# First adapter stack written by ScalarE, an earlier expert-factor split, opening products of ones, and padded rows

**Trace summary.** One profiled execution on the slowest core, in us unless ns is written; L12 is line 12 of the kernel. 1 busy time (PEld: TensorE's weight loads), 2 busy tenths in 40 slices (PEclk: granted clock), 3 DMA queues, 4 the chain that ended last, 5 costly groups with the idle time before them and its releaser, 6 DMA issues.

```text
span 706.0 us, 9245 instructions
## 1 busy us (share of the span) xinstructions
PE 689.2 (98%) x3360; PEld 602.7 (85%) x3360; DVE 412.1 (58%) x664; ACT 219.8 (31%) x391; POOL 259.9 (37%) x214
## 2 busy tenths in 40 slices
PE   6999999899999999999999999999899999999997
PEld 6999999687888787888899999997678887878886
DVE  6555576378845376652573753683887336746413
ACT  6434334243222033220514244252442302422200
POOL 0462113034683050393124322020647524207820
PEclk9999999999999999999999999999999999999999
DMA  8254766993669936257832744799827896545633
GB/s 332 86 166 161 248 204 228 346 369 129 206 212 312 314 110 210 78 157 246 305 125 76 260 152 155 239 330 306 341 91 239 272 323 200 152 147 146 195 107 120
DMA packets 74595, 148.13 MB, mean 210 GB/s; under 512 B 7604, under 2 KB 38452, under 8 KB 74550
## 3 DMA queue, kind: packets, MB, share of 16 engines
q1 hardware_dynamic: 70998, 139.01, 59.3%
q10 hardware_dynamic: 2016, 6.42, 2.7%
q0 software_dynamic: 1536, 2.10, 1.0%
HBM read 98.42 MB, written 47.32 MB: 206 GB/s over the span
## 4 chain that ended last, share of the span: by engine, by line
PE 84%; DMA 5%; DVE 5%; SPq 4%; issue 1%; ACT 1%
PE ps L460 26%; PE ps L461 26%; PE ps L462 26%; PE ps L535 3%; PE ps L584 2%; DMA x_raw<-in_xT 2%; DMA x_raw<-x_scratch 2%; DVE f_hl L899 2%; DVE x_hl L899 2%; SPq L339 1%; SPq L346 1%; DMA form_scratch<-f_hl 1%; PE ps L556 1%; DVE lb_hl L899 1%; SPq L304 1%
## 5 line engine op out<-in xcount | busy, mean ns | idle before, releaser
L460 PE MATMUL ps<-x_hl,a_hl 128*128 128x512 f32 x448 | 176.8, 395 | 1.3 <-ACT u L812 1.3
L462 PE MATMUL ps<-x_hl,a_hl 128*128 128x512 f32 x448 | 175.0, 391 | 0.0
L461 PE MATMUL ps<-x_hl,a_hl 128*128 128x512 f32 x448 | 175.0, 391 | 0.0
L460 PE MATMUL ps<-e_hl,w_hl 128*128 128x388 f32 (+1 forms) x432 | 147.2, 341 | 5.9 <-DVE e_hl L899 5.9
L461 PE MATMUL ps<-e_hl,w_hl 128*128 128x388 f32 (+1 forms) x432 | 146.7, 340 | 0.0
L462 PE MATMUL ps<-e_hl,w_hl 128*128 128x388 f32 (+1 forms) x432 | 146.6, 339 | 0.0
L460 PEld LDWEIGHTS ps<-x_hl,a_hl 128*128 128x128 f32 x448 | 84.6, 189 | 18.8 <-ACT u L812 1.5
L462 PEld LDWEIGHTS ps<-x_hl,a_hl 128*128 128x128 f32 x448 | 84.5, 189 | 18.0
L461 PEld LDWEIGHTS ps<-x_hl,a_hl 128*128 128x128 f32 x448 | 84.6, 189 | 17.3
L460 PEld LDWEIGHTS ps<-e_hl,w_hl 128*128 128x128 f32 x432 | 81.6, 189 | 6.0 <-DVE w_hl L899 5.9
L461 PEld LDWEIGHTS ps<-e_hl,w_hl 128*128 128x128 f32 x432 | 81.7, 189 | 0.0
(11 more groups left out here) (111 smaller groups left out, 955.8 us busy)
## 6 DMA issues: line engine op xcount, KB each, us to landing
a_hl<-form_scratch SPq DMA_DIRECT2D x112, 512.0 KB, 4.4
form_scratch<-f_hl SPq DMA_DIRECT2D x56, 512.0 KB, 7.1
e_raw<-in_ext SPq DMA_DIRECT2D x12, 580.0 KB, 8.4
w_raw<-in_w ACTq DMA_DIRECT2D x12, 512.0 KB, 3.4
x_raw<-in_xT SPq DMA_DIRECT2D x6, 1024.0 KB, 8.0
x_raw<-x_scratch SPq DMA_DIRECT2D x6, 1024.0 KB, 6.9
x_scratch<-x_raw SPq DMA_DIRECT2D x16, 256.0 KB, 2.8
out_T<-x_raw SPq DMA_DIRECT2D x16, 256.0 KB, 2.8
```

The lines of the kernel that those rows point to most:

```text
L460: nc.tensor.matmul(dst, w_hi, m_hi, start=start, stop=False, skip_group_check=again)
L461: nc.tensor.matmul(dst, w_hi, m_lo, start=False, stop=False, skip_group_check=again)
L462: return nc.tensor.matmul(dst, w_lo, m_hi, start=False, stop=stop, skip_group_check=again)
```

**Timings so far.**

| what | value |
|---|---|
| median of 3 runs | 707.36 us (707.25 to 708.08) |
| profiled execution: its own time, its span | 707.65 us, 706.0 us |
| TensorE busy | 689.2 us, 98% of the span |
| VectorE, ScalarE, GpSimd busy | 412.1, 219.8, 259.9 us |
| first matmul | 5.93 us; matmuls of 388 and 384 columns start 0.32 to 0.33 us apart up to 9.29 us, 0.18 us behind it |
| layer 0, first matmul behind the first `logits`: granted TensorE clock | 0.85 (141 to 143 us), 0.50 (143 to 145), 0.79 (145 to 147), 1.00 (147 to 150) |
| products of 512 columns at the full clock | 40 starts from 151.70 to 160.78 us, 0.227 us apart |
| DMA, 124 to 132 and 150 to 155 us | busy share 1.07 and 1.04 of 16 engines |

**Reference program.**

```python
def cond(x, W, b, A, B, scale, ids):          # per batch one adapter
    low = einsum('bsi,bri->bsr', x, A[ids])
    return x @ W.T + b + scale[ids] * einsum('bsr,bor->bso', low, B[ids])
def ffn(x, W, b, Wr, A, B):
    p, i = top_k(softmax(x @ Wr.T), 2)
    w = sum(one_hot(i, 8) * (p / p.sum())[..., None], axis=1)
    return x @ W.T + b + 2.0 * einsum('ter,eor,te->to', einsum('td,erd->ter', x, A), B, w)
x = x + ffn(cond(x, ...0), ...0)
x = x + ffn(cond(x, ...1), ...1)
```

**Modification.** Four parts. ScalarE, and no longer DMA, writes the first chunk's `stack` and `rlog` of each layer (for `s` = 0), in two steps with a semaphore each. The split of the experts' factor `lb_hl` moves ahead of the routing on ScalarE and VectorE, and two of ScalarE's copies of W1 move ahead of its split of block B12. TensorE begins with nine products of ones, whose result is overwritten. The rows of `e_hl` are padded from 1160 to 1168 columns and those of `px_hl` from 136 to 144, and the three column ranges of the fold go from 388, 388, 384 to 400, 400, 360.

```diff
-OBW = -(-EXT // (4 * NOB)) * 4
+OBW = -(-EXT // (16 * NOB)) * 16
+E_PITCH, HX_PITCH = (-(-n // 16) * 16 for n in (EXT, HX))
-        e_hl = place("e_hl", [P, KT, 2, EXT], f32r, x_at)
+        e_hl = place("e_hl", [P, KT, 2, E_PITCH], f32r, x_at)
-        px_hl = place("px_hl", [P, KT, 2, HX], f32r)
+        px_hl = place("px_hl", [P, KT, 2, HX_PITCH], f32r)
...
# sync: the DMAs of the first stack go, those of the second stay
-                first_stack(l, 0)
                 load_ring(l, 0, 4)
                 load_x(l, 0, B12)
-                first_stack(l, 1)
+                first_stack(l)
...
# tensor
-                pe.wait_ge(d_stack[tb], 64 * (g + 1))
+                if tb:
+                    pe.wait_ge(d_stack[1], 64 * (g + 1))
+                elif g % SUPER:
+                    pe.wait_ge(d_stack[0], 64 * (l + 1))
+                else:
+                    pe.wait_ge(S["stack_in"], l + 1)
...
+            pe.wait_ge(S["warm_ones"], 1)
+            for _ in range(9):
+                nc.tensor.matmul(ps[:, H_BANK, :], hg_hl[:, 0, 0, 0:P], hg_hl[:, 0, 0, :], start=True, stop=True)
...
                     pe.wait_ge(S["lb_lo"], l + 1)
+                    pe.wait_ge(S["stack_out"], l + 1)
...
# scalar
+            def first_stack(l):
+                act.wait_ge(S["bw_lo"], NOB * (l + 1))
+                act.wait_ge(S["bwr_done"], l + 1)
+                if l:
+                    act.wait_ge(S["pe_logit"], NCH * l)
+                    act.wait_ge(S["pe_out"], 16 * SUPER * l)
+                nc.scalar.copy(rlog[0][0:LOW, :], bwr[0:LOW, :])
+                for cols, done in ((slice(D, D + ER), "stack_in"), (slice(0, D), "stack_out")):
+                    for i, hl in enumerate((0, 1, 0)):
+                        ins = nc.scalar.copy(stack[0][i * LOW:(i + 1) * LOW, cols], bw_st[0:LOW, hl, cols].bitcast(f32))
+                    ins.then_inc(S[done], 1)
...
+                    if s == 0:
+                        first_stack(l)
+                        act.wait_ge(S["d_lb"], 16 * (l + 1))
+                        nc.scalar.copy(lb_hl[:, 0, :], lb_raw[:, 1, :]).then_inc(S["lb_hi"], 1)
                     inner(g, 0)
                     top_exp(g, 0)
                     if s == 0:
+                        keep_w1(l, g, 0)
+                        keep_w1(l, g, 1)
                         x_split(l, g, B12)
-                        keep_w1(l, g, 0)
-                    for m in range(1, KH):
+                    for m in range(1 if s else 2, KH):
                         keep_w1(l, g, m)
                     hg_split(g, 0)
                     x_split(l, g, B22)
-                    if s == 0:
-                        act.wait_ge(S["d_lb"], 16 * (l + 1))
-                        nc.scalar.copy(lb_hl[:, 0, :], lb_raw[:, 1, :]).then_inc(S["lb_hi"], 1)
...
# vector
+            nc.vector.memset(hg_hl[:, 0, 0, :].bitcast(f32), 1.0).then_inc(S["warm_ones"], 1)
...
                     adapters(l, g, 0, True)
                     if s:
                         x_split(g, B12)
+                    else:
+                        dve.wait_ge(S["lb_hi"], l + 1)
+                        sub(lb_hl[:, 1, :], lb_raw[:, 1, :], lb_hl[:, 0, :].bitcast(f32)).then_inc(S["lb_lo"], 1)
                     routing(g, 0)
...
                     x_split(g, B22)
-                    if s == 0:
-                        dve.wait_ge(S["lb_hi"], l + 1)
-                        sub(lb_hl[:, 1, :], lb_raw[:, 1, :], lb_hl[:, 0, :].bitcast(f32)).then_inc(S["lb_lo"], 1)
```

More of the change, by code:

```diff
@@ L94, in fused_layers @@
             "p_copied px_hi px_lo form_sum form_hi form_lo "
-            "bw_hi bw_lo bwr_done bias_done bias_r_done router_cols ones_done mul_done "
+            "bw_hi bw_lo bwr_done bias_done bias_r_done stack_in stack_out warm_ones router_cols ones_done mul_done "
             "pe_unit pe_brow pe_bias pe_s pe_hx pe_h pe_logit pe_gate pe_m pe_out "
@@ L140, in fused_layers @@
         w0_raw = place("w0_raw", [P, 2, 2, D], f32, w0_at)
-        E_TILE = 2 * EXT * 4
+        E_TILE = 2 * E_PITCH * 4
         assert x_at + KT * E_TILE <= w0_at
-        e_hl = place("e_hl", [P, KT, 2, EXT], f32r, x_at)
-        e_raw = place("e_raw", [P, KT, 2, EXT], f32, x_at)
+        e_hl = place("e_hl", [P, KT, 2, E_PITCH], f32r, x_at)
+        e_raw = place("e_raw", [P, KT, 2, E_PITCH], f32, x_at)
         ring_at = at[0]
@@ L246, in load_e @@
             def load_e(l, k):
-                sp.dma_start(e_raw[:, k, 1, :], ext[l, k * P:(k + 1) * P, :]).then_inc(d_e[k], 16)
+                sp.dma_start(e_raw[:, k, 1, 0:EXT], ext[l, k * P:(k + 1) * P, :]).then_inc(d_e[k], 16)
             def load_first(l):
@@ L340, in load_ring @@
                              forms[l, j, :, m, :, :].rearrange("p k n -> p (k n)")).then_inc(d_ring[n % NM], 16)
-            def first_stack(l, tb):
-                rows = slice(tb * LOW, (tb + 1) * LOW)
+            def first_stack(l):
+                tb, rows = 1, slice(LOW, 2 * LOW)
                 for i, hl in enumerate((0, 1, 0)):
@@ L666, in e_split @@
                 act.wait_ge(d_e[k], 16 * (l + 1))
-                nc.scalar.copy(e_hl[:, k, 0, :], e_raw[:, k, 1, :]).then_inc(S["e_hi"], 1)
+                nc.scalar.copy(e_hl[:, k, 0, 0:EXT], e_raw[:, k, 1, 0:EXT]).then_inc(S["e_hi"], 1)
             def first(l):
@@ L715, in p_evac @@
                 act.wait_ge(S["p_copied"], KT * NOB * l + (r + 1) * NOB)
-                nc.scalar.copy(px_hl[:, k_of(r), 0, :], p_raw[:, pair % 2, half, D:EXT]).then_inc(S["px_hi"], 1)
+                nc.scalar.copy(px_hl[:, k_of(r), 0, 0:HX], p_raw[:, pair % 2, half, D:EXT]).then_inc(S["px_hi"], 1)
             def form_split(l, pair):
@@ L807, in keep_w1 @@
                     act.wait_ge(S["d_bw"], 32 * (l + 1))
-                    for tb in range(2):
-                        act.wait_ge(d_stack[tb], 64 * (g + 1))
+                    act.wait_ge(S["stack_out"], l + 1)
+                    act.wait_ge(d_stack[1], 64 * (g + 1))
                 if g:
@@ L911, in e_split @@
                 dve.wait_ge(S["e_hi"], (KT - 2) * l + i - 1)
-                sub(e_hl[:, k, 1, :], e_raw[:, k, 1, :], e_hl[:, k, 0, :].bitcast(f32)).then_inc(S["e_lo"], 1)
+                sub(e_hl[:, k, 1, 0:EXT], e_raw[:, k, 1, 0:EXT], e_hl[:, k, 0, 0:EXT].bitcast(f32)).then_inc(S["e_lo"], 1)
             def first(l):
@@ L954, in acc_row @@
                         dve.wait_ge(S["acc_done"], KT * l + k)
-                    ins = nc.vector.scalar_tensor_tensor(acc[:], e_hl[:, k, hl, :].bitcast(f32), b0_sb[:, k:k + 1],
+                    ins = nc.vector.scalar_tensor_tensor(acc[:], e_hl[:, k, hl, 0:EXT].bitcast(f32), b0_sb[:, k:k + 1],
                                                          acc[:], op0=ALU.mult, op1=ALU.add)
@@ L960, in px_split @@
                 dve.wait_ge(S["px_hi"], KT * l + r + 1)
-                sub(px_hl[:, k_of(r), 1, :], p_raw[:, r // 2 % 2, r % 2, D:EXT],
-                    px_hl[:, k_of(r), 0, :].bitcast(f32)).then_inc(S["px_lo"], 1)
+                sub(px_hl[:, k_of(r), 1, 0:HX], p_raw[:, r // 2 % 2, r % 2, D:EXT],
+                    px_hl[:, k_of(r), 0, 0:HX].bitcast(f32)).then_inc(S["px_lo"], 1)
             def form_split(l, pair):
@@ L1241, in make_t3 @@
                     pool.wait_ge(S["d_bw"], 32 * (l + 1))
-                    for tb in range(2):
-                        pool.wait_ge(d_stack[tb], 64 * (g + 1))
+                    pool.wait_ge(S["stack_out"], l + 1)
+                    pool.wait_ge(d_stack[1], 64 * (g + 1))
                     pool.wait_ge(S["form_lo"], NM * KH * (l + 1))
```

**Predicted.** TensorE was taken to bound the kernel; 4.7 us (waits and clock) + 1.2 (start) + 2.5 (fold) + 0.5 (router factors) = 8.9 us gained, giving 698.5 us, range 692.5 to 703.5 us.

**Outcome.** The kernel now needs 1.3% less time.

| | before | after |
|---|---|---|
| median | 708.08 us (707.25 to 710.39, 5 runs) | 698.85 us (697.64 to 700.53, 5 runs) |
| ratio | | 0.9866, 95% interval 0.9849 to 0.9884 |
| profiled execution: its own time, its span | 707.65 us, 706.0 us | 700.53 us, 698.8 us |
| TensorE busy | 689.2 us | 692.1 us, nine matmuls more |

What follows compares the result with a forecast made beforehand.

Steps and rivals of the forecast that it cites:

- the largest term: Waits and half clock before the second chunk's logits: about 4.7 us kept over both layers.
- two others: Full clock early at the kernel's start, 1.2 us, and padded rows in the fold, 2.5 us.
- The waits and the clock behind them: First logits, experts' factor, W1 copies: 7.1 us of TensorE waits plus 1.8 us half clock, 8.9 us removed there.
- Each layer keeps 2 to 2.6 us, the rest returns as a wait at the second chunk's logits: Block B22 lands only 1.5 to 2 us sooner, so about 4.7 of 8.9 us stays over both layers.
- The start, 1.2 us: Opening products run while TensorE waits for data; full clock at about 6 us, not 9.29, gives 1.2 us.
- The fold, 2.5 us: Fold matmuls take 176 ns, not 171.5; if unaligned rows cost the surplus, about 5 us is lost; 2.5 us counted.
- The router factors, 0.5 us: Aligned router factors were counted as a gain of 0.5 us.
- The way to no gain: Returning wait halves clock at second chunk's logits; 360-column matmuls no shorter than 384, 400 longer (about 3 us lost): 708 us.

**Why the prediction was right, and which of its terms were not.**

698.5 us was predicted and 698.85 us measured, 9.2 us below the kernel before. The main place of the gain was right, but that the number fits so well is luck: the largest term came out twice as large as forecast, two others came out far too small, and half clock that nobody had forecast took back some of the rest.

**The main cause.** ScalarE, and no longer DMA, writes the first adapter stack. TensorE then does not wait for that DMA, and block B22, which is loaded behind it, lands sooner. Put alone onto the kernel before, this took it from 707.75 to 702.83 us (ratio 0.9927, 0.9898 to 0.9956); with the stack put back to DMA, the changed kernel took 705.49 us of 707.75. The early split of the experts' factor takes away the wait that this uncovers. With the stack's move alone TensorE waited 2.0 us for the factor; with both moves, and nothing else, it waited for nothing behind the start of the program, and the kernel took 700.96 us against 707.10 us (ratio 0.9904, 0.9870 to 0.9939). The stretch from W1 to the second chunk's routers, which holds all the waits, went from 32.6 and 31.7 us in the two layers to 27.6 and 27.2 us. By the medians the factor's move adds 1.2 us to the 4.9 us of the stack's, which the two intervals do not tell from nothing; that the wait is gone is what shows it.

**The rest of the gain.** The two moves alone give 6.1 of the 9.2 us. The changed kernel without the early copies of W1 took 697.30 us on the same chip, 3.7 us less than the two moves alone. Some 1.6 us of that are the padding, the column ranges and the ones, by the two executions at a mean clock of 1.0 (698.79 and 697.21 us). The other 2 us go with the clock: of the two moves alone, three of five executions had a mean clock of 0.995, of the other kernel none of four. Whether the ones or the padding have a part in that was not tried.

**The waits and the clock behind them, 8.9 us at their place: right.** The prediction added 3.6 us at the first logits, 2.2 us for the factor, 1.3 us for ScalarE's copies of W1 and 1.8 us of half clock (the granted clock from 141 to 147 us makes it 1.7 us). With the two moves the stretch that holds them became 9.6 us shorter, in the changed kernel some 10 us.

**"Each layer keeps 2 to 2.6 us, the rest returns as a wait at the second chunk's logits": wrong, and the step that failed.** It took the chain from block B22's landing to those logits to be fixed but for 1.5 to 2 us of DMA. In the kernel with both moves the operand of those logits was ready 39.0 us behind W1's start, and 44.1 us before: 5.1 us sooner. So the logits still had 0.6 us of slack, and nothing came back; in the changed kernel they waited 0.6 us, in layer 1 alone. One term was too small and one was missing:

- The DMA. B22 landed 16.0 us behind W1's start with both moves and 19.5 us before, 3.5 us sooner and not 1.5 to 2. In the kernel before, the 16 DMA engines were fully busy from 134.5 to 139.5 us but moved 235 GB/s; the kernel with both moves had 385 GB/s from 134.5 to 139 us, as fully busy (first and second line; the last two numbers of each are the busy share of the DMA engines and GB/s). The kernel before had a second such stretch behind it, 205 GB/s from 142 to 144 us. The kernel with both moves, which still has the second chunk's stack by DMA, had one alone, 232 GB/s from 139 to 141 us.

```profile
134.50:139.50 5.00, 4.34 (x20) 3.26 (x18) 0.00 (x0) 0.00 (x0) 0.00 (x0) 1.00 1.04 235
...
134.50:139.00 4.50, 4.50 (x22) 3.72 (x21) 1.23 (x1) 2.80 (x3) 0.00 (x0) 1.00 1.04 385
```

- The way from B22's landing to the operand, which was 24.6 us before and 23.0 us with both moves. GpSimd's sums for T2 (`c`) are in it, and ScalarE and VectorE split each of them as it comes. In the kernel before, the four sums took 7.37 us, with VectorE's split of the factor beside them; with both moves they took 6.39 us. Here are the sums and the split before, and the sums with both moves:

```profile
159.10 7.37 POOL L1258 TENSOR_TENSOR c<-w,x_raw 128x512 f32<-128x512 f32 x4
159.61 2.31 DVE L899 TENSOR_TENSOR lb_hl<-lb_raw,lb_hl 128x1024 fp32r<-128x1024 f32 x1
...
156.31 6.39 POOL L1277 TENSOR_TENSOR c<-w,x_raw 128x512 f32<-128x512 f32 x4
```

Moved ahead of the routing, the same subtraction takes 1.23 us and not 2.31 us, with GpSimd idle and at a time when VectorE waited anyway. The other 0.6 us lie in VectorE's subtraction that makes the operand, 1.30 us before and 0.70 us with both moves; its reason stays open. With the stack's move alone the four sums took 7.36 us again, and the way from B22's landing to the operand was 25.0 us, so the factor's early split is what shortened it.

**The start, 1.2 us: 0 to 0.5 us.** The ones did give the full clock by the second matmul of the fold, not at 9.29 us. But TensorE then outran the splits and waited for `e_hl` (0.2 us) and `w_hl` (0.5 us). The 36th matmul behind the first one started at 14.02 us, against 13.89 us before. That execution of the kernel before had its full clock early: in the two others that open without the ones, with the stack's move alone and with both moves, the full clock came at 10.7 and 10.6 us and that matmul started at 14.48 and 14.51 us. In the five with the ones it started at 13.98 to 14.15 us.

**The fold, 2.5 us: 0.7 us.** The prediction gave padded rows half a chance of curing a surplus per matmul (its 4.5 ns over 1296 matmuls are 5.8 us, not 5). They do not cure it: from the starts, matmuls of 400 columns cost 181 ns and those of 360 cost 164.5 ns, 0.42 ns a column and 14 ns over, and the unpadded ones of 388 and 384 columns lie within 2 ns of the same line (177 and 176 ns). The fold up to the bias became 0.34 us shorter in layer 1, and in layer 0, from its 73rd matmul on, 0.34 us as well (96.73 to 96.39 us). The Trainium skill, TensorE: Matmul & The Clock Gate, section "Wait — 56ns, not 53.3ns?", has a fixed cost per matmul of about 2.5 ns that shows only at the full clock. The trace agrees that it shows only there: at half clock, 388 columns are 0.32 us apart, which is the columns alone. The size does not agree; 14 ns is what is measured here.

**The router factors, 0.5 us: right.** Each of the eight groups of 24 matmuls went from 5.58 to 5.52 us. Padding, ranges and ones together, alone on the kernel before, made 707.03 us of 707.75 us, a ratio of 0.9988 (0.9964 to 1.0012), which is no gain that can be told from none.

**The way to no gain did not come.** The prediction feared half clock behind the second chunk's logits and 360-column matmuls as long as those of 384. Those logits waited 0.6 us at most in the changed kernel, with no half clock behind them, and the 360 columns took 164.5 ns, those of 384 before took 176 ns.

**What was not foreseen.** In the profiled execution of the changed kernel the clock fell to half behind the bias in both layers and cost 1.5 us each time. The executions with a mean clock of 1.0 took 697.64 and 698.85 us, the one with 0.995 took 700.53 us. The kernel with both moves alone shows the same: 698.79 us at 1.0, and 700.96 to 702.17 us at 0.995. What decides on it is not shown by these runs.

**The early copies of W1** gave nothing: without them the changed kernel took 697.30 us (against 707.10 us). They can do harm. ScalarE stands before them until the store of the adapters' rows has landed (2.9 us in layer 0 of the changed kernel), and its later work waits with it. With the factor's split put back late, the changed kernel took 708.66 us, no gain at all: TensorE waited 8.2 us for the factor in the two layers and worked at half clock behind each wait. With the same late factor, but no early copies, no padding and no ones, it waited 2.0 us (702.83 us). What the traces show beside that is ScalarE's wait, 3.9 us before the copies in the former and none in the latter; the changed kernel with both late was not run.

**What to carry to other kernels.**

When TensorE's waits lie one behind the other in one stretch, price the removal of each with the others removed too: here one move alone uncovered the next wait, and where a wait grew to 4 us the half clock behind it cost half as much again. Before moving work to the front of an engine's queue, ask what that work waits for, since all behind it waits with it. Before writing that saved time "comes back" at a later wait, list everything in the chain to it, small work beside it on other engines included, and ask which of that the change moves as well. Price a small DMA in a full queue by how long the engines are busy with it; here the load behind it landed 3.5 us sooner without it, where 1.5 to 2 us were estimated.

**What the runs showed of the hardware that was not expected.**

- The clock can fall with TensorE busy: after 2 us of one-column matmuls (18 of them, 111 ns apart) it stood at 0.50 from 119 to 122 us in the profiled execution of the changed kernel (mean clock 0.995), and two other executions of that kernel had a mean clock of 1.0.
- VectorE's split of the experts' factor (128x1024) took 2.31 us beside GpSimd's sums and 1.23 us with GpSimd idle; the sum that ran beside it took 2.27 us, its neighbours 1.74 us.
- Of 128x512, 128x400 and 128x360 matmuls with a weight load each, the starts lie 227, 181 and 164 ns apart at the full clock, 14 ns more than the columns at 2.4 GHz. The 388 and 384 columns of unpadded rows (177 and 176 ns) lie 1 to 2 ns above that.
- The stack's DMAs (three of 144 KB on 32 partitions and one of 1 KB in rows of 32 bytes, for each chunk) and the loads between them went with 235 GB/s of fully busy engines (134.5 to 139.5 us of the kernel before), where other stretches reach 385 to 410 GB/s. Which of these DMAs was the slow one was not tried.
